# Feature-major x of the first sequence by TensorE transposes, and a product phase with one accumulation per bank and the outputs between the next tile's products

### What does this kernel compute?

```python
x = x + 0.5 * ffn(layernorm(x), Win, bin_, W1, b1, W2, b2, Wout, bout)
x = x + attn(layernorm(x), Wq, bq, Wqa, bqa, Wk, bk, Wka, bka, Wt, bt)
x = x + 0.5 * ffn(layernorm(x), Win, bin_, W1, b1, W2, b2, Wout, bout)

def attn(hidden, ...):                 # 16 heads of 64
    mixed_q, mixed_k = hidden @ Wq + bq, hidden @ Wk + bk
    q_w = softmax((mixed_q @ Wqa + bqa) * scale, axis=1)       # over the sequence
    pooled_q = einsum('bsh,bshd->bhd', q_w, heads(mixed_q))
    mixed_qk = mixed_k * pooled_q
    k_w = softmax((mixed_qk @ Wka + bka) * scale, axis=1)
    pooled_k = einsum('bsh,bshd->bhd', k_w, heads(mixed_qk))
    return (pooled_k * mixed_q) @ Wt + bt + mixed_q

def ffn(x, ...):                       # 64 channels, 16 inner units each
    s = einsum('btd,dm->btm', x, Win) + bin_
    h = relu(s[..., None] * W1 + b1)
    g = einsum('btmh,mh->btm', h, W2) + b2
    return einsum('btm,md->btd', g, Wout) + bout
```

### What was edited?

In the first sequence the loads of xT are left out. Instead TensorE transposes each block of `xN_s` (8 transposes of 128x128 into one bank read as bfloat16), and ScalarE (blocks 0 and 2) and VectorE (blocks 1 and 3) copy the result to `xT_s`. The transposes of tile k+1 stand in stage k of phase A between the transposed scales of the feed-forward step and its sum. They use banks 2 and 3, so the additions of phase A, in both sequences, use two banks and not four.

In phase C a block's products fill one bank with all its 8 chunks and then the other, each with a semaphore count of its own, and each half waits for its own bank. The four outputs of tile k stand one behind the last products of tile k+1 and three behind the first three products of tile k+2. The orders of VectorE and ScalarE follow; the 16 inner units are made in two parts of 8.

```diff
+    turned = [pb[2][:].bitcast(BF16), pb[3][:].bitcast(BF16)]
...
     units = []
-    for k in range(NT + 1):
-        units += [("m", k, b) for b in range(4) if k < NT]
-        units += [("o", k - 1, b) for b in range(4) if k > 0]
+    for k in range(NT + 2):
+        for b in range(4):
+            if k < NT:
+                units.append(("m", k, b))
+            if b < 3 and 0 <= k - 2 < NT:
+                units.append(("o", k - 2, b + 1))
+            if b == 3 and 0 <= k - 1 < NT:
+                units.append(("o", k - 1, 0))
     unit_no = {u: i for i, u in enumerate(units)}
...
             t0 = si * SEQ + t * TT
-            e.dma_start(out=xT_s[:, t, :, :], in_=xT_r[:, :, t0:t0 + TT]).then_inc(
-                S["ld_xT%d" % t], 16)
+            if si > 0:
+                e.dma_start(out=xT_s[:, t, :, :], in_=xT_r[:, :, t0:t0 + TT]).then_inc(
+                    S["ld_xT%d" % t], 16)
             e.dma_start(out=xN_s[:, blocks(t), :],
...
 
+        def turn(t):
+            e.wait_ge(S["ld_xN%d" % t], 16)
+            for b in range(4):
+                n = 2 * t + b // 2
+                if n > 0:
+                    e.wait_ge(S["v_xt" if b % 2 else "s_xt"], n)
+                for c in range(NCH):
+                    mm = e.transpose(turned[b % 2][:, blk(c)], xN_s[:, 4 * t + b, blk(c)],
+                                     eyeb_s[:])
+                mm.then_inc(S["p_xt"], 1)
+
         def phase_a(si):
+            if si == 0:
+                turn(0)
             if si > 0:
...
                     q = si * NT + k
-                    e.wait_ge(S["ld_xT%d" % k], 16 * (si + 1))
+                    if si > 0:
+                        e.wait_ge(S["ld_xT%d" % k], 16 * si)
+                    else:
+                        e.wait_ge(S["s_xt"], 2 * (k + 1))
+                        e.wait_ge(S["v_xt"], 2 * (k + 1))
                     e.wait_ge(S["v_pj"], 2 * q)
...
                     ffn_in(fidx(si, 0, k - 1))
+                if si == 0 and k + 1 < NT:
+                    turn(k + 1)
                 if 0 <= k - 2 < NT:
...
                         n = 8 * (si * NT + t) + u
-                        if 8 * t + u >= 4:
-                            e.wait_ge(S["v_x1"], n - 3)
-                        e.matmul(pb[u % 4][:], gte_s[0:65, blk(4 * t + u // 2)],
+                        if 8 * t + u >= 2:
+                            e.wait_ge(S["v_x1"], n - 1)
+                        e.matmul(pb[u % 2][:], gte_s[0:65, blk(4 * t + u // 2)],
                                  wx_s[0:65, half(u % 2)], start=True, stop=True).then_inc(
...
 
-        def unit_wait(si, u):
-            i = unit_no[u] - 2
-            if i >= 0:
-                kind, k, b = units[i]
+        def bank_free(si, i, v):
+            if i >= 2:
+                kind, k, b = units[i - 2]
                 e.wait_ge(S["v_x2" if kind == "m" else "v_x3"],
-                          2 * (4 * (si * NT + k) + b) + 2)
+                          2 * (4 * (si * NT + k) + b) + 1 + v)
 
         def products(si, k, b):
-            u = ("m", k, b)
-            unit_wait(si, u)
+            i = unit_no["m", k, b]
             q = si * NT + k
-            if b == 0 and k >= 2:
-                e.wait_ge(S["v_ext"], 8 * (q - 1))
-            outs = (pb[pair(u)][:], pb[pair(u) + 1][:], pb[4 + k % 2][:, b * NX:(b + 1) * NX])
-            for c in range(NCH):
-                for g in range(3):
-                    e.matmul(outs[g], xT_s[:, k, c, blk(b)], m_s[:, c, cgrp(g)],
+            for v in range(2):
+                bank_free(si, i, v)
+                out = pb[2 * (i % 2) + v]
+                ext = pb[4 + k % 2][:, b * NX:(b + 1) * NX]
+                if v == 1 and b == 0 and k >= 2:
+                    e.wait_ge(S["v_ext"], 8 * (q - 1))
+                for c in range(NCH):
+                    e.matmul(out[:], xT_s[:, k, c, blk(b)], m_s[:, c, half(v)],
                              start=(c == 0), stop=False)
-            for g in range(3):
-                mm = e.matmul(outs[g], gte_s[:, blk(4 * k + b)], mg_s[:, cgrp(g)],
-                              start=False, stop=True)
-            mm.then_inc(S["p_mm"], 1)
+                    if v == 1:
+                        e.matmul(ext, xT_s[:, k, c, blk(b)], m_s[:, c, D:ME],
+                                 start=(c == 0), stop=False)
+                if v == 1:
+                    e.matmul(ext, gte_s[:, blk(4 * k + b)], mg_s[:, D:ME], start=False, stop=True)
+                e.matmul(out[:], gte_s[:, blk(4 * k + b)], mg_s[:, half(v)],
+                         start=False, stop=True).then_inc(S["p_mm"], 1)
 
         def outputs(si, k, b):
-            u = ("o", k, b)
-            unit_wait(si, u)
-            f = fidx(si, 1, k)
+            i = unit_no["o", k, b]
             if b == 0:
-                e.wait_ge(S["s_g"], 2 * (f + 1))
+                e.wait_ge(S["s_g"], 2 * (fidx(si, 1, k) + 1))
             for v in range(2):
-                mm = e.matmul(pb[pair(u) + v][:], go_s[:, blk(b)], wx_s[0:64, half(v)],
-                              start=True, stop=True)
-            mm.then_inc(S["p_o"], 1)
+                bank_free(si, i, v)
+                e.matmul(pb[2 * (i % 2) + v][:], go_s[:, blk(b)], wx_s[0:64, half(v)],
+                         start=True, stop=True).then_inc(S["p_o"], 1)
 
         def phase_c(si):
-            for k in range(NT + 1):
+            for k in range(NT + 2):
                 if k < NT:
                     products(si, k, 0)
+                if 0 <= k - 2:
+                    outputs(si, k - 2, 1)
+                if 0 <= k - 1 < NT:
+                    ffn_in(fidx(si, 1, k - 1))
+                if k < NT:
                     products(si, k, 1)
-                if k > 0:
-                    ffn_in(fidx(si, 1, k - 1))
+                if 0 <= k - 2:
+                    outputs(si, k - 2, 2)
                 if k < NT:
                     products(si, k, 2)
-                if k > 0:
+                if 0 <= k - 2:
+                    outputs(si, k - 2, 3)
+                if 0 <= k - 1 < NT:
                     ffn_sum(fidx(si, 1, k - 1))
                 if k < NT:
                     products(si, k, 3)
-                if k > 0:
-                    for b in range(4):
-                        outputs(si, k - 1, b)
+                if 0 <= k - 1 < NT:
+                    outputs(si, k - 1, 0)
 
...
 
-        def inner(f):
-            e.wait_ge(S["s_sT"], f + 1)
-            for h in range(FI):
+        def inner(f, first, end):
+            if first == 0:
+                e.wait_ge(S["s_sT"], f + 1)
+            for h in range(first, end):
                 n = FI * f + h
...
 
+        def turned_out(t):
+            for b in (1, 3):
+                e.wait_ge(S["p_xt"], 4 * t + b + 1)
+                e.tensor_copy(out=xT_s[:, t, :, blk(b)],
+                              in_=turned[1].rearrange("p (c n) -> p c n", n=128)).then_inc(
+                    S["v_xt"], 1)
+
         def phase_a(si):
+            if si == 0:
+                turned_out(0)
             for k in range(NT + 3):
...
                                            op1=ALU.add).then_inc(S["v_var0"], 1)
+                if si == 0 and k + 1 < NT:
+                    turned_out(k + 1)
                 if 0 <= k - 1 < NT:
-                    inner(fidx(si, 0, k - 1))
+                    inner(fidx(si, 0, k - 1), 0, FI)
                 if 0 <= k - 2 < NT:
...
                             e.wait_ge(S["s_sq"], sq_end["a", si, t])
-                        e.tensor_tensor(out=xN_s[:, b, half(u % 2)], in0=pb[u % 4][:],
+                        e.tensor_tensor(out=xN_s[:, b, half(u % 2)], in0=pb[u % 2][:],
                                         in1=xN_s[:, b, half(u % 2)], op=ALU.add).then_inc(
...
                 n = 4 * (si * NT + k) + b
-                u = ("m", k, b)
-                e.wait_ge(S["p_mm"], n + 1)
+                pair = 2 * (unit_no["m", k, b] % 2)
                 nb = 4 * k + b
                 for v in range(2):
-                    e.scalar_tensor_tensor(out=xN_s[:, nb, half(v)], in0=pb[pair(u) + v][:],
+                    e.wait_ge(S["p_mm"], 2 * n + 1 + v)
+                    e.scalar_tensor_tensor(out=xN_s[:, nb, half(v)], in0=pb[pair + v][:],
                                            scalar=stats["r1"][:, nb:nb + 1],
...
                 n = 4 * (si * NT + k) + b
-                u = ("o", k, b)
+                pair = 2 * (unit_no["o", k, b] % 2)
                 nb = 4 * k + b
                 slot = nb % 4
-                e.wait_ge(S["p_o"], n + 1)
                 if n >= 4:
                     e.wait_ge(S["d_ob%d" % slot], 16 * (n // 4))
                 for v in range(2):
-                    e.tensor_tensor(out=ob_s[:, slot, half(v)], in0=pb[pair(u) + v][:],
+                    e.wait_ge(S["p_o"], 2 * n + 1 + v)
+                    e.tensor_tensor(out=ob_s[:, slot, half(v)], in0=pb[pair + v][:],
```

(55 more changed lines are left out.)

### What did one profiled run look like?

One profiled execution on the slowest core, in us unless ns is written; L12 is line 12 of the kernel. 1 busy time (PEld: TensorE's weight loads), 2 busy tenths in 40 slices (PEclk: granted clock), 3 DMA queues, 4 the chain that ended last, 5 costly groups with the idle time before them and its releaser, 6 DMA issues.

```text
span 1082.9 us, 15491 instructions; the slowest of 8 cores (1059.4 to 1082.9 us)
## 1 busy us (share of the span) xinstructions
PE 734.8 (68%) x4894; PEld 353.0 (33%) x4942; DVE 538.0 (50%) x1515; ACT 323.4 (30%) x659; POOL 36.6 (3%) x49
## 2 busy tenths in 40 slices
PE   0325166464547998888986677654459989889984
PEld 0222033221423443333332333312324433334331
DVE  3515066474133145665666588763232265555566
ACT  0332268552001122222222688750001222221221
POOL 1000001000000000000000000000000000000000
PEclk9955565555557998998898567756559999998896
DMA  5997989850700055778777993002500001111113
GB/s 161 160 137 115 126 123 143 147 85 1 155 2 1 2 78 114 151 153 153 148 150 152 179 147 58 1 1 29 128 1 1 2 31 57 69 78 78 78 78 156
DMA packets 45763, 98.22 MB, mean 91 GB/s; under 512 B 3634, under 2 KB 20274, under 8 KB 45044
## 3 DMA queue, kind: packets, MB, share of 16 engines
q0 software_dynamic: 33952, 52.73, 35.2%
q1 hardware_dynamic: 11732, 44.50, 11.2%
HBM read 114.29 MB, written 35.65 MB: 138 GB/s over the span
## 4 chain that ended last, share of the span: by engine, by line
PE 52%; issue 21%; DVE 13%; ACT 8%; DMA 2%; POOL 1%; POOLq 1%; DVEq 0%; ACTq 0%
PE pb L524 24%; PE pb L330 9%; PE pb L489 6%; ACT junk_s L989 6%; DVE r_s L946 5%; PE pb L527 3%; DMA xN_s<-xN 2%; PE pb L409 2%; DVE xN_s L892 2%; PE pb L467 1%; PE pb L434 1%; PE pb L379 1%; PE pb L498 1%; DVE hbuf_s L796 1%; PE pb L501 1%
## 5 line engine op out<-in xcount | busy, mean ns | idle before, releaser
L989 ACT ACTIVATE junk_s<-xN_s 128x1024 bf16<-128x1024 bf16 x192 | 202.9, 1057 | 366.9 <-DVE xN_s L892 253.8
L524 PE MATMUL pb<-m_s,xT_s 128*128 128x512 bf16 (+1 forms) x1496 | 266.5, 335 | 12.9 <-DVE r_s L946 9.6
L524 PEld LDWEIGHTS pb<-m_s,xT_s 128*128 128x128 bf16 x1536 | 123.2, 102 | 150.9 <-issue 45.8
L892 DVE SCALAR_TENSOR_TENSOR xN_s<-pb,stat_r,xN_s 128x512 bf16<-128x512 f32 x128 | 90.1, 746 | 155.4 <-PE pb L527 155.4
L659 DVE TENSOR_SCALAR hbuf_s<-sT_s,inner_s,nb_s 128x256 bf16<-128x256 bf16 x512 | 134.3, 343 | 46.3 <-ACT sT_s L1004 46.2
L330 PE MATMUL pb<-hbuf_s,w2d_s 128*128 128x256 bf16 x512 | 130.0, 322 | 33.2 <-DVE hbuf_s L659 33.0
L330 PEld LDWEIGHTS pb<-hbuf_s,w2d_s 128*128 128x128 bf16 x512 | 50.9, 100 | 110.1 <-issue 101.0
L946 DVE TENSOR_TENSOR r_s<-pb,xN_s 128x512 f32<-128x512 f32 x128 | 78.5, 682 | 5.6 <-PE pb L538 4.8
L739 DVE TENSOR_TENSOR xN_s<-pb,xN_s 128x512 bf16<-128x512 f32 x128 | 78.0, 682 | 4.9 <-PE pb L379 4.4
L489 PE MATMUL pb<-r_s 128*128 128x512 bf16 (+1 forms) x376 | 62.7, 328 | 15.1 <-DVE r_s L871 14.8
L538 PE MATMUL pb<-wx_s,go_s 64*128 64x512 bf16 x128 | 42.0, 413 | 37.0 <-DVE r_s L946 18.8
(11 more groups left out here) (171 smaller groups left out, 552.0 us busy)
## 6 DMA issues: line engine op xcount, KB each, us to landing
out<-r_s SPq DMA_DIRECT2D x64, 512.0 KB, 3.0
xT_s<-xT POOLq DMA_DIRECT2D x16, 1024.0 KB, 17.7
xN_s<-xN POOLq DMA_DIRECT2D x16, 1024.0 KB, 21.7
r_s<-wqT_l SPq DMA_DIRECT2D x1, 4096.0 KB, 16.4
r_s<-wkT_l POOLq DMA_DIRECT2D x2, 2048.0 KB, 31.7
r_s<-wq_l POOLq DMA_DIRECT2D x2, 2048.0 KB, 22.5
m_s<-wk_l POOLq DMA_DIRECT2D x2, 2048.0 KB, 17.8
r_s<-wt_l POOLq DMA_DIRECT2D x2, 2048.0 KB, 23.7
```

The costliest lines, as they stand in the source:

```text
L524: e.matmul(outs[g], xT_s[:, k, c, blk(b)], m_s[:, c, cgrp(g)], start=(c == 0), stop=False)
L892: e.scalar_tensor_tensor(out=xN_s[:, nb, half(v)], in0=pb[pair(u) + v][:], scalar=stats["r1"][:, nb:nb + 1], in1=xN_s[:, nb, half(v)], op0 ...
L989: e.activation(out=junk_s[:], in_=xN_s[:, nb, :], func=AF.Square, bias=0.0, scale=1.0, accum_out=stats[key][:, nb:nb + 1]).then_inc(S["s_s ...
```

### What were the times without the change?

| | value |
|---|---|
| time, median of 3 runs | 1077.43 us (1072.74 to 1077.5) |
| the profiled execution's own time | 1084.44 us |
| span of its slowest core (core 2) | 1082.9 us |
| spans of the 8 cores | 1059.4 to 1082.9 us |
| busy: TensorE, VectorE, ScalarE | 734.8, 538.0, 323.4 us |
| moved by DMA | 98.22 MB |
| chain that ended last: TensorE, issue, VectorE, ScalarE, DMA | 52%, 21%, 13%, 8%, 2% |

### What was predicted before the run?

It took phase C as bound by TensorE's list, with waits at the outputs, and the first phase A as paced by loads. 1077 - 52 (phase C) - 25 (phase A) + 3 (two banks) = 1003 us, range 975 to 1040.

### Did it help?

Run time went down by 6.2%.

The changed kernel takes 1009.45 us (median of 4 runs, 1008.25 to 1010.02) against 1077.47 us; the ratio to the kernel before is 0.9381, with a 95% interval of 0.935 to 0.9413. One of the four runs of before was disturbed (1124.19 us) and is left out of the ratio.

What follows compares the result with a forecast made beforehand.

Steps and rivals of the forecast that it cites:

- That TensorE's stop at the four outputs and the low clock behind it are what phase C can win: Phase C: four outputs hold TensorE 5.3 us for under 2 us of matmul work; products behind take 5.9 us, others 3.7.
- With the outputs singly between products: Phase C: VectorE then has some 3.7 us for each pair of banks, so TensorE should seldom wait.
- 24.5 us a tile: Phase C, both sequences: a tile takes 24.5 us, 3.8 less than the 28.3 before.
- 16 tiles of it: Phase C, both sequences: the saving of 3.8 us a tile, counted over 16 tiles as 60 us.
- forecast 3.8 us: Phase C: the saving expected per tile, from 28.3 to 24.5 us.
- About 17 us of VectorE work a tile, so TensorE should seldom wait: Phase C: VectorE has about 17 us of work a tile and some 3.7 us for each pair, so TensorE seldom waits.
- Phase A of the first sequence 25 us shorter: First sequence: without xT the loads need about half, compute takes over, and phase A ends 25 us earlier.
- 17 to 19 of the prediction: Phase A, first sequence: stages become 17 to 19 us with the transposes, but early ones are short.
- 3 to 5 of the prediction: Phase A, first sequence: transposes and copies add 3 to 5 us a stage ahead of the inner units.
- Two banks for the additions of phase A, +3 us: Phase A: two banks for the additions cost some 0.3 us a stage, about 3 us in all.
- -52: Phase C, both sequences: 60 us saved, less about 8 us for new waits for a bank and a longer tail.

### Why was the prediction right in size, and where its steps missed?

The forecast was 1003 us in a range of 975 to 1040; measured were 1009.45. Of the 76 us between the profiled runs, 45 lie in the two phases C and 37 in the first phase A, and 7.7 were given back in the second phase A.

**The main cause of the gain.** It has two parts. In phase C it is the filling of one bank after the other in place of both at once. VectorE then has one addition and not two to do behind a tile's fourth block, and the next tile may begin when one bank is free; TensorE's stop at the four outputs is shorter, and the granted clock falls less often. With that alone taken from a kernel that is otherwise the same (the outputs behind the fourth block in both), the time went from 1011.5 to 1048.2 us. In the tile read, the stop grew from 4.0 to 5.34 us, the clock fell from 1.00 to 0.75 in it and to 0.67 behind it, and the tile took 27.9 us and not 24.2. Of the six stops of the second sequence all were followed by a slow block and not three. In phase A of the first sequence it is the missing xT loads: with them put back and the transposes kept the kernel took 1050.3 us, and phase A ended at 261.9 us and not at 216.4.

**That TensorE's stop at the four outputs and the low clock behind it are what phase C can win: right.** Before, the stop was 5.34 us at a clock of 0.81, and the block behind it ran at 0.64 and took 6.6 us, against 4.2 at full clock. The prediction put the matmul work of the stop at under 2 us; the rows have 2.77 us of busy time in it, so less of it was waiting than it said. After, the clock is 1.00 in the whole stretch of products. The levels are 1.2 and 2.4 GHz; these means say that TensorE spent part of each of those stretches at the lower one. The Trainium skill ("TensorE: Matmul & The Clock Gate", section "HAM oscillation — how this bites in real kernels") says that idle gaps of TensorE bring its clock to half, and that the work behind a gap then starts slow. The rows of before and of the run with both banks filled at once agree, with 2.4 and 2.2 us lost in the block behind a stop of 5.3 us (6.6 and 6.4 us against 4.2).

**"With the outputs singly between products" as the step that frees it: wrong.** This is the step of the prediction that failed. With the outputs put back behind the fourth block the kernel took 1011.5 us, 2 us more than the change. With the outputs spread but both banks of a block accumulated at once it took 1060.1 us, slower than with the whole of the old phase C (1054.5). Against that old phase C, counting and freeing banks by halves gave 6.3 us (1048.2), filling one bank after the other 36.7 more (1011.5), and spreading the outputs the last 2.1 (1009.45). The prediction's sum has no term for the accumulation. The order makes products always use the same two banks, so it lives on the first bank coming free half a block early; without that 12 blocks in a sequence waited 0.9 us each, and the waits for scaled sums and inner units grew from 6.9 and 6.0 us to 9.8 and 8.9.

The stop of four outputs is bound by VectorE, whose additions follow each other without a gap. Counted from the first output to the next product it went from 5.2 to 4.06 us with the accumulation by bank. At the front VectorE gets to its first addition for an output 0.84 us behind the first output and not 1.26, as one half of the block is already added. At the back the next products begin behind its fifth such addition and not its sixth, 0.7 us sooner. These two make up the 1.1 us.

**24.5 us a tile: right; 16 tiles of it: a count that was too high.** Measured are 24.2 us in the tile read. But the stop stands between products only six times in a sequence, as the outputs of the last two tiles lie behind the last product. Twelve stops at the forecast 3.8 us are 45.6 us, and phase C lost 45.0. The prediction took 60 and set 8 against it for new waits and a longer tail. The waits are already in the 24.2 us, and the tail, from the last product to the end, did not grow (26.5 us before, 24.6 after).

**About 17 us of VectorE work a tile, so TensorE should seldom wait: right for the work, not quite for the waits.** VectorE is busy 16.6 us of a tile of 24.2. Two waits of about 1 us came in, one for the scaled sums and one for the inner units, both behind the new order of VectorE's work. They eat most of what the spread outputs won: against the kernel with the outputs behind the fourth block TensorE is 7.1 us less busy in the second sequence's products and 5.0 us more idle.

**Phase A of the first sequence 25 us shorter: right in kind, the size too small.** It is 37.1 us shorter on the slowest core of the profiled runs and 27.6 us by the medians of their eight cores. The profiled run of before was 7 us slower than its median; taking 68.0 us between the medians and the other phases as profiled leaves some 29 us for this term (an estimate). The two steady stages take 17.5 us, inside the 17 to 19 of the prediction (VectorE's last addition of a tile begins at 137.2, 154.8 and 172.3 us). They are few: one of 23.0 us and one of 16.3 us stand ahead of them, and the last three, behind the last transpose, take 14.4, 14.4 and 10.1 us. Transposes and copies thus cost a stage 3.1 us (17.5 against 14.4), within the 3 to 5 of the prediction. ScalarE's 91 us and TensorE's 28 us of waiting for x are gone altogether.

**Two banks for the additions of phase A, +3 us: the size was wrong.** The second phase A grew by 7.7 us, from 13.8 to 14.7 us a stage (means of the first six) where the prediction had some 0.3 us more. With two banks TensorE's matmul of 0.60 us and VectorE's addition of 0.70 us wait for each other, and two of each take 1.53 us (600.28 to 601.80). The granted clock of that phase fell from 0.65 to 0.55, and the median of that matmul grew from 377 to 585 ns. With four banks in the second sequence and nothing else changed that phase was back at 124.8 us, at a clock of 0.61.

Put together: -52 was -45.0, -25 was -37.1, +3 was +7.7, and phases B gave -1.8, which is -76.2 between the profiled spans. That the sum came within 7 us of the median is luck in good part: against the profiled runs the first term gained 7 us too much, the second 12 too little, and the third cost 5 too little; and the profiled run of before was itself 7 us above its median.

### What carries over to other kernels?

Where an engine that empties banks bounds a stop of the matmul engine, first ask how many evictions must happen after the last matmul of a block. Filling two banks one after the other, each with its own count, takes one of the two out and adds no matmul. Count a saving by the stops that really lie between the work that it delays, not by tiles. Price the clock with the stop: here a low clock behind a stop cost 1.4 to 2.9 us in the next block (5.6 to 7.1 us against 4.2, with the old phase C), more than the 1.1 us by which the stop shrank. A load that only repeats data in another layout can pace a phase; here taking it out also brought the cores together (their spans were 1059.4 to 1082.9 us and are 1002.8 to 1006.7). A feature that one part of a change needs (two banks for transposes in one sequence) should not be applied to the parts that don't need it.

### What did the hardware show that was not expected?

- Stretches with the same eight output matmuls differ in the clock behind them. With both banks filled at once all six stops of the second sequence (5.2 us each, first output to next product) are followed by a block of 5.7 to 6.8 us. With one bank after the other (4.06 us each) three of six are, at 5.86, 5.85 and 5.33 us, and behind the other three the block takes 4.17 us at 1.00. With the outputs spread none is. The length of the stop alone does not tell which, as all six of these last 4.06 us; what does stays open.
- Copies out of PSUM in bfloat16 differ by engine: 128x1024 transposed values take VectorE 692 ns and ScalarE 1024 ns, both to `xT_s` in phase A. VectorE takes 690 ns for the additions of 128x512 float32 in the same phase, half the elements. The Trainium skill ("VectorE: DVE Perf Modes", section "The perf-mode tier table (the rule you actually need)") gives single-source copies out of PSUM up to twice the rate of additions; these two rows agree.
- Eight transposes of 128x128 take TensorE 0.6 us (142.43 to 143.05 us in the chain of after), in a stretch whose granted clock is 1.00, so the 32 of a tile cost 2.5 us at that clock.
